# The first token norm of a window-attention and token-attention kernel, with its centring on TensorE and image 1's columns in the next block

### Which function is being tuned?

```python
x = x + _L0_conv_ref(_gn(x), ...)            # window attention, projected, added to x
t = _to_tokens(x)                             # 16 x 3136 x 32
t = t + _L1_attn_ref(_ln_t(t), ln_w, ln_b)
...
def _ln_t(v, eps=1e-05):                      # the first token norm
    m = jnp.mean(v, axis=-1, keepdims=True)
    s = jnp.var(v, axis=-1, keepdims=True)
    return (v - m) / jnp.sqrt(s + eps)

def _L1_attn_ref(x, ln_weight, ln_bias):
    xn = x / jnp.maximum(jnp.linalg.norm(x, axis=-1, keepdims=True), 1e-12)
    sim = jnp.einsum('bnd,bmd->bnm', xn, xn) / TEMP
    sim = jax.nn.softmax(sim, axis=-1)
    sim = sim + jax.nn.softmax(sim, axis=-2)
    x_neg = jnp.einsum('bnm,bmd->bnd', sim, x)
    y = x - SCALE * x_neg
    ...
```

### What was edited?

The last row of the window attention is projected and added in two halves of its columns, its peak is subtracted on VectorE, its denominators are copied ahead of its numerators, and VectorE takes part of the copies. The centring of the norm becomes an fp32 product with a constant matrix (identity less 1/32 within each group of 32 channels), which stands where the plain transposes stood; the plain transposes follow into other banks. ScalarE squares the centred values straight from PSUM, VectorE sums them by banks and scales them from PSUM. Only image 0's parts are transposed in this block, by two engines that share the evictions; image 1's are finished, transposed and evicted among the first jobs of the next block, where GpSimd also turns the unit vectors back into normed ones.

```diff
+    centre = np.eye(128, dtype=np.float32) - (group[:, None] == group[None]).astype(np.float32) / C
...
@@ SyncE, first block
+            sp.dma_start(centre[:], d["c_centre"]).then_inc(ld_centre, 16)
-            sp.wait_ge(left_ev, IMAGES * len(PC))
-            for a, b in ((1, 0), (0, 1), (2, 2)):
-                sp.dma_start(right[1][b * C:(b + 1) * C, 0:N], left[1][a * C:(a + 1) * C, 0:N]).then_inc(res["right_in"], 16)
@@ GpSimd, first block
-            for u in range(UNITS):
+            for u in range(UNITS - 1):
...
-            for i in range(IMAGES):
-                pool.tensor_tensor(un[:, i], un[:, i], dev[:, i * TILES:(i + 1) * TILES, None].broadcast_to([128, TILES, C]), ALU.mult)
@@ TensorE, first block
+                if u == UNITS:
...
+                    idle_products(pe, ps_qk[0][:], ident16, 4)
...
-            idle_products(pe, ps_qk[0][:], ident16, 4)
-            project(NROW - 1)
-            idle_products(pe, ps_qk[0][:], ident16, 3)
-            pe.wait_ge(x1_done, NROW)
+            turn(UNITS - 1)
+            project(LAST - 1)
+            idle_products(pe, ps_qk[0][:], ident16, 1)
+            attend(UNITS - 1)
+            project_half(0)
+            pe.wait_ge(o_ev, 4 * UNITS - 4)
             idle_products(pe, ps_qk[0][:], ident16, 5)
+            project_half(1)
+            idle_products(pe, ps_qk[0][:], ident16, 2)
+            pe.wait_ge(x1_done, NROW + 1)
+            idle_products(pe, ps_qk[0][:], ident16, 2)
...
-                    end = pe.transpose(t_banks[k][:, (t - t0) * 128:(t - t0 + 1) * 128], flat[:, t:HFULL:HT], ident)
+                    end = pe.matmul(t_banks[k][:, (t - t0) * 128:(t - t0 + 1) * 128], flat[:, t:HFULL:HT], centre[:], start=True, stop=True)
+                end.then_inc(un_mm, 1)
...
+            for k, (t0, t1) in enumerate(TC):
+                for t in range(t0, t1):
+                    end = pe.transpose(part_banks[1][k][:, (t - t0) * 128:(t - t0 + 1) * 128], flat[:, t:HFULL:HT], ident)
                 end.then_inc(tt_mm, 1)
...
@@ ScalarE, first block
+            def outputs(x):
...
+                if x == UNITS - 2:
+                    order = order[0:2]
+                if x == UNITS - 1:
+                    order = ((den, 0), (den, 1), (num, 0), (num, 1))
...
+                if u == UNITS:
+                    act.wait_ge(x1_done, LAST - 1)
+                    pack(range(0, (LAST - 1) * WIN), 0, HW)
...
+            outputs(UNITS - 2)
+            turned_out(UNITS - 1)
             act.preload_act_table_set(SQRT_SET)
+            outputs(UNITS - 1)
...
+            for k in range(len(TC)):
+                act.wait_ge(un_mm, k + 1)
+                act.activation(sq[:, 4 * C * 4 * k:4 * C * 4 * (k + 1)], t_banks[k], ACT.Square).then_inc(ln_a, 1)
...
+            act.activation(length[:], ssq[:], ACT.Sqrt, scale=1 / XSCALE ** 2).then_inc(ln_a, 1)
+            act.activation(sd[:], ssq[:], ACT.Sqrt, bias=eps[:], scale=1 / C).then_inc(ln_a, 1)
             act.preload_act_table_set(EXP_LN_SET)
+            columns_out(0)
+            act.wait_ge(unit_done, 1)
+            for k in (0, 2):
+                act.copy(parts[0][:, :, k, :], un[:, 0]).then_inc(hi_done, 1)
+            columns_out(1)
+            columns_out(2)
+            act.wait_ge(unit_done, 2)
+            act.copy(parts[1][:, :, 0, :], un[:, 1]).then_inc(hi_done, 1)
+            for k, side in ACT_PARTS:
+                act.wait_ge(part_mm, 2 * k + side + 1)
+                act.copy(*part_out(k, side)).then_inc(part_ev, 1)
@@ VectorE, first block
+                if u == UNITS - 1:
+                    dve.wait_ge(max_done, UNITS)
+                    s = prob[:, b % 2].rearrange("p w h k -> p (w h) k")
+                    dve.tensor_tensor(s, s, peak[:, b % 2, :, None].broadcast_to([P2, NWIN * 2, L]), ALU.subtract).then_inc(sub_last, 1)
...
+            divide_half(0)
+            add_row(LAST - 1)
...
+            divide_half(1)
+            add_half(0)
+            add_half(1)
...
-            dve.tensor_reduce(total[:], by_token(t_tm[:]), AX.X, ALU.add).then_inc(ln_v, 1)
...
+                dve.tensor_reduce(ssq[:, 16 * k:16 * (k + 1)], by_token(sq[:, 512 * k:512 * (k + 1)]), AX.X, ALU.add).then_inc(ln_v, 1)
...
             for i in range(IMAGES):
-                dve.tensor_tensor(unit[:, i], un[:, i], wide(scale, i), ALU.mult).then_inc(unit_done, 1)
-            for i in range(IMAGES):
-                dve.wait_ge(hi_done, (1, 3)[i])
-                dve.tensor_tensor(parts[:, i, :, 1, :], unit[:, i], parts[:, i, :, 0, :], ALU.subtract).then_inc(lo_done, 1)
-                dve.tensor_copy(parts[:, i, :, 3 - i, :], parts[:, i, :, 0, :]).then_inc(hi_copy, 1)
+                for k, (t0, t1) in enumerate(TC):
+                    dve.tensor_tensor(un[:, i, 0:2 * HT].rearrange("p (h t) c -> p h t c", h=HALVES)[:, :, t0:t1],
+                                      t_banks[k].rearrange("p (t h b c) -> p h t b c", h=HALVES, b=IMAGES, c=C)[:, :, :, i],
...
+            dve.wait_ge(unit_done, 2)
+            dve.wait_ge(hi_done, 1)
+            dve.tensor_tensor(parts[0][:, :, 1, :], un[:, 0], parts[0][:, :, 0, :], ALU.subtract).then_inc(lo_done, 1)
+            dve.tensor_copy(parts[0][:, :, 3, :], parts[0][:, :, 0, :]).then_inc(hi_copy, 1)
+            for k, side in DVE_PARTS:
+                dve.wait_ge(part_mm, 2 * k + side + 1)
+                dve.tensor_copy(*part_out(k, side)).then_inc(part_ev, 1)
@@ second block: SyncE, TensorE, VectorE, GpSimd
+            sp.wait_ge(left1_ev, len(PC))
+            for a, b in ((1, 0), (0, 1), (2, 2)):
+                sp.dma_start(right[1][b * C:(b + 1) * C, 0:N], left[1][a * C:(a + 1) * C, 0:N]).then_inc(right_in, 16)
...
             for j, (kind, n, c) in enumerate(JOBS):
                 run(j)
+                if 1 <= j <= 3:
+                    for k in ((0, 1), (2,), (3,))[j - 1]:
+                        turn_left(k)
+                if j == 4:
+                    pe.wait_ge(left1_ev, len(PC))
...
-                    if JOB["s", i, s] <= j - 2 and j >= i * (NS + 5):
+                    if JOB["s", i, s] <= j - 2 and j >= (4, NS + 5)[i]:
...
+            dve.tensor_tensor(parts1[:, :, 1, :], un[:, 1], parts1[:, :, 0, :], ALU.subtract).then_inc(parts_in, 1)
+            dve.tensor_copy(parts1[:, :, 2, :], parts1[:, :, 0, :]).then_inc(parts_in, 1)
+            dve.reciprocal(inv_sd[:], sd[:]).then_inc(sd_done, 1)
...
+            for k, (t0, t1) in enumerate(PC):
+                dve.wait_ge(left1_mm, k + 1)
+                n0, n1 = 128 * t0, min(128 * t1, N)
+                dve.tensor_copy(left[1][0:3 * C, n0:n1], turn_bank(k)[:, 0:n1 - n0]).then_inc(left1_ev, 1)
...
+            pool.wait_ge(parts_in, 1)
+            pool.wait_ge(back_done, 2)
             for i in range(IMAGES):
+                pool.tensor_tensor(un[:, i], un[:, i], spread(back, i), ALU.mult).then_inc(un_done, 1)
```

More of the change, by code:

```diff
@@ L173, in window_attention @@
         prob_t = sb("a_prob_t", [P2, 2, NWIN, P2])
[L175 to L179, removed]
+        centre = sb("a_centre", [128, 128])
+        sq = sb("a_sq", [128, HT * 4 * C + IMAGES * C])
+        parts = [sb("a_parts0", [128, TILES, 4, C], F16), res["parts1"]]
+        ssq, length, scale = (sb(f"a_tok{i}", [128, IMAGES * TILES]) for i in range(3))
+        sd, longest = res["sd"], res["longest"]
+        eps = sb("a_eps", [128, 1])
         ps_qk = [ctx.enter_context(nc.psum_tensor(f"a_ps_qk{i}", [128, 512], F32)) for i in range(2)]
@@ L359, in project, with project_half @@
                 pe.matmul(ps_v[:, 0:ROW], w_p[:], o_row[:], start=True, stop=True).then_inc(p_mm, 1)
+            def project_half(half):
+                pe.wait_ge(norm_done, NROW + half)
+                if half:
+                    pe.wait_ge(x1_done, LAST)
+                cols = slice(half * ROW // 2, (half + 1) * ROW // 2)
+                pe.matmul(last_banks[half][:, 0:ROW // 2], w_p[:], o_row[:, cols], start=True, stop=True).then_inc(p_mm, 1)
             pe.wait_ge(qk_ready, 2)
             queries_keys(0)
-            for u in range(UNITS + 2):
+            for u in range(UNITS + 1):
                 n, b = divmod(u, STRIPS)
@@ L411, in _ @@
-            idle_products(pe, ps_qk[0][:], ident16, 7)
-            for step, count in ((2, 3), (3, 4), (4, 7), (5, 2), (7, 2), (8, 1), (9, 2), (11, 3)):
+                    end = pe.matmul(t_banks[k][:, (t - t0) * 128:(t - t0 + 1) * 128], flat[:, t:HFULL:HT], centre[:], start=True, stop=True)
+                end.then_inc(un_mm, 1)
+            for m, at in ((centre, 0), (ident, IMAGES * C)):
+                for h in range(HALVES):
+                    s = slice(h * IMAGES * C, (h + 1) * IMAGES * C)
+                    end = pe.matmul(tail_bank[h * HTAIL:(h + 1) * HTAIL, at:at + IMAGES * C], flat[s, HFULL:HN], m[s, s], start=True, stop=True)
@@ L418, in _ @@
             for i in range(IMAGES):
[L419 to L435, removed]
```

(192 more changed lines are left out.)

109 lines of the change are left out of this document (63 added, 46 removed).

### What did one profiled run look like?

One profiled execution on the slowest core, in us unless ns is written; L12 is line 12 of the kernel. 1 busy time (PEld: TensorE's weight loads), 2 busy tenths in 40 slices (PEclk: granted clock), 3 DMA queues, 4 the chain that ended last, 5 costly groups with the idle time before them and its releaser, 6 DMA issues. The chain is left out here.

```text
span 478.7 us, 8562 instructions; the slowest of 8 cores (473.2 to 478.7 us)
## 1 busy us (share of the span) xinstructions
PE 415.5 (87%) x3474; PEld 178.3 (37%) x3474; DVE 348.0 (73%) x421; ACT 333.1 (70%) x561; POOL 58.5 (12%) x61
## 2 busy tenths in 40 slices
PE   0599999979758898889999999998999999787695
PEld 0378777843412222222323332332233333222353
DVE  2575768845912541455699999999999999998562
ACT  2329769663658998999999888886989897212511
POOL 0575443210361000000000000000000000000000
PEclk9999999958969999999999999999999999999767
DMA  6000000000020000000000000000000000000001
GB/s 171 0 0 3 2 1 1 1 1 0 1 52 1 1 1 0 4 0 3 2 2 1 3 1 1 1 1 1 2 1 1 1 1 1 1 0 0 2 2 70
DMA packets 1890, 4.11 MB, mean 9 GB/s; under 512 B 553, under 2 KB 985, under 8 KB 1850
## 3 DMA queue, kind: packets, MB, share of 16 engines
q1 hardware_dynamic: 1306, 2.89, 2.1%
q10 hardware_dynamic: 544, 0.66, 0.5%
HBM read 2.06 MB, written 0.84 MB: 6 GB/s over the span
## 5 line engine op out<-in xcount | busy, mean ns | idle before, releaser
L1266 DVE SCALAR_TENSOR_TENSOR b_wid<-b_prob 128x3136 f16<-128x3136 f32 (+1 forms) x50 | 168.2, 3417 | 3.6 <-ACT b_prob L1183 3.6
L1183 ACT ACTIVATE b_prob<-b_psum 128x784 f32<-128x784 f32 (+1 forms) x200 | 152.6, 827 | 22.9 <-PE b_psum L1004 11.7
L1083 PE MATMUL b_psum<-b_prob,b_u_sc 128*32 128x384 f32 (+3 forms) x800 | 86.2, 506 | 1.8 <-ACT b_y_out L1214 1.1
L1004 PE MATMUL b_psum<-right,left 99*128 99x392 f16 (+1 forms) x400 | 85.2, 332 | 1.5 <-ACT b_prob L1183 1.3
L1173 ACT ACTIVATE b_wid<-b_psum 128x1088 f32<-128x1088 f32 (+12 forms) x72 | 73.1, 1026 | 7.9 <-PE b_psum L1013 7.3
L1013 PE MATMUL b_psum<-right,left 96*128 96x512 f16 (+8 forms) x188 | 48.1, 363 | 15.8 <-ACT b_wid L1173 9.7
L1004 PEld LDWEIGHTS b_psum<-right,left 99*128 99x128 f16 (+1 forms) x400 | 30.4, 98 | 81.0 <-ACT b_prob L1183 65.5
L927 DVE TENSOR_TENSOR b_e_sum<-b_wid,b_e_sum 128x1344 f32<-128x1344 f32 (+12 forms) x16 | 17.6, 1120 | 27.5 <-ACT b_wid L1173 27.4
L1528 POOL MEMSET gate<- 96x64 f32 x1 | 0.1, 148 | 296.3 <-POOLq L839 296.3
L927 DVE TENSOR_TENSOR b_prob<-b_wid,b_prob 128x1344 f32<-128x1344 f32 (+12 forms) x16 | 17.6, 1119 | 25.7 <-ACT b_wid L1173 25.6
L1013 PEld LDWEIGHTS b_psum<-right,left 96*128 96x128 f16 (+1 forms) x188 | 13.2, 99 | 59.8 <-ACT b_wid L1173 41.8
(11 more groups left out here) (279 smaller groups left out, 468.2 us busy)
## 6 DMA issues: line engine op xcount, KB each, us to landing
a_x_cm<-x SPq DMA_DIRECT2D x1, 784.0 KB, 7.5
right<-left SPq DMA_DIRECT2D x3, 196.0 KB, 3.3
w_sb<-w SPq DMA_DIRECT2D x2, 256.0 KB
out<-d_o_all SPq DMA_DIRECT2D x1, 512.0 KB, 2.7
pack<-c_pack ACTq DMA_DIRECT2D x1, 374.0 KB, 9.3
out<-d_o_all SPq DMA_DIRECT2D x1, 288.0 KB, 3.0
b_col_dram<-b_row_sb SPq DMA_DIRECT2D x14, 1.5 KB
pack<-c_pack ACTq DMA_DIRECT2D x1, 131.0 KB, 7.3
```

Of the source, the lines that this page charges most:

```text
L1004: end = pe.matmul(out[:, a, :], left[i][0:rows, t * 128:t * 128 + m], right[i][0:rows, n0 + a * h:n0 + (a + 1) * h], start=True, stop=True)
L1083: end = pe.matmul(y_banks[q * C:(q + 1) * C, k, 0:w], u_sc[0:m, i, t, :], group_columns(prob[n % P_BUFS][0:m], q, k), start=t == 0, stop=F ...
L1183: act.activation(prob[n % P_BUFS][0:m, c * GR:(c + 1) * GR].rearrange("p (a n) -> p a n", a=2), bank_of(JOB["p", n, c])[0:m, :, 0:CH], ACT ...
L1266: dve.scalar_tensor_tensor(wid[n % W_BUFS][0:m, 0:N], p, PSCALE * C1 / C2, p, ALU.add, ALU.mult, accum_out=w_sum[0:m, n:n + 1]).then_inc(w ...
```

### How long did it take before?

| what | before |
|---|---|
| time, median | 480.66 us (lowest 480.17) |
| the profiled execution's own time | 480.54 us |
| its span on the slowest core | 478.7 us |
| spans of the 8 cores | 473.2 to 478.7 us |
| busy PE, DVE, ACT, POOL | 415.5, 348.0, 333.1, 58.5 us |
| mean granted clock of that core | 0.955 |

### Faster or slower?

The kernel now needs 3.7% less time.

The changed kernel takes 463.35 us (median; 462.02 to 463.76) against 480.42 us before: a ratio of 0.963, with a 95% interval of 0.9609 to 0.9651, so 17.1 us less. The forecast was 468.5 us with a range of 463.5 to 473.5; the median is faster than the range allows by 0.15 us, and its four runs lie on both sides of that bound. The kernel before was run several times, with medians from 480.42 to 480.77 us; runs in a slower state of the chip (508 us and above) are left out. The profiled execution took 463.46 us, with spans of 457.3 to 461.6 us; the page is that of core 6, which is the slowest.

What follows compares the result with a forecast made beforehand. Nothing overlaps where the change acts, and the score stage behind is bound by ScalarE, so savings move the end one for one: 480.7 − 13.6 + 1.5 gives 468.5 us, range 463.5 to 473.5.

Steps and rivals of the forecast that it cites:

- last row of the window attention: End of first block: halves, denominators first and copies shared with VectorE end packing near 106.9, not 111.17; 4.3 us gained.
- the norm: First block, packing's end to second scaling's end: 13.1 us falls to 8.4 with fp32 centring products; 4.7 us gained.
- the hand-over: Between blocks, last evicted column to the next block's first product: no gain forecast, 0 us.
- the parts with their columns: End of first block: one image instead of two, evicted by two engines, takes 5.0 us, not 9.6; 4.6 us gained.
- the next block's first jobs: Second block: image 1's remainder, transposes and evictions, with column sums held back to the fifth job, cost 1.5 us.
- The loss that I feared: Second block: evictions stretched fourfold by GpSimd delay fifth job and column sums 10 us; ends at 484.7 us.
- the clock as a risk only: TensorE at half clock from 99.6 to 104; if that lasts through the products, they cost 3 us more.

### Why was the prediction wrong: the hand-over was counted as a loss?

The direction was right, and two of the three stretches that were to get shorter, the last row of the window attention and the parts with their columns, did so as forecast or by a little more. The time was missed, 463.35 us where 468.5 us was forecast (its terms add up to 468.6) with 463.5 as the lower end, because of two steps, which err in opposite ways: on the profiled cores the next block's first jobs and the hand-over to it (from the last evicted column to its first product) gave 7.0 us more than forecast, the last row 1.2 more, the norm 3.6 less. That the time is only 5 us off is luck, as the misses cancel in part.

**The main cause of the gain.** More than half of the 17.1 us come from image 1's work, which stood alone between the two blocks and now runs beside the first jobs of the second. With image 1's low parts, transposes, evictions (on ScalarE alone) and the issue of its copies put back at the end of the first block, and all else as changed, the kernel took 472.93 us against 463.35: these alone are worth 9.6 us.

**The step that failed most: the next block was charged 1.5 us for the work moved into it, and the hand-over was put at no gain.** I priced what the moved work would cost where it goes and not what its leaving frees. On the profiled cores two things were freed, 5.5 us in all.
- The three copies of image 1 took SyncE 1.84 us to issue after the last eviction, when all else was done, and no engine entered the second block before that. With their issue alone moved into the second block, in the kernel before, the first product of the second block came 0.64 us behind the last eviction instead of 2.83, and the time fell from 480.77 to 479.01 us.
- In the kernel before TensorE ran nothing from 131.94 to 136.70 us and was granted half its clock (1.2 of 2.4 GHz, 0.50 in the windows) from 136 to 144 us. In the changed kernel the gap is 1.4 us on every core. On five cores, the profiled one among them, the clock stayed at 1.00 and the way from the second block's first product to its tenth exponential took 12.54 us instead of 15.87; on the other three the clock fell for some 3 us and the same way took 14.0. With idle products (their results are not used) across the hand-over, in the kernel before, the three cores that held the clock took 12.45 us, though the column sums were not held back there as in the changed kernel; so the clock makes this gain, and not the order of the sums. Why it falls on one core and not on another with the same gap stays open. The Trainium skill, in "TensorE: Matmul & The Clock Gate", section "Part 1: The HAM clock gate", says that "the default state is throttled, and activity releases the throttle"; the trace agrees for the gap of 4.76 us, with 0.50 behind it and 1.00 again from 146 us on, while TensorE was at work.

The loss that I feared did not come. VectorE evicted image 1's columns in two pairs of 1.28 and 0.99 us, done at 126.68, with GpSimd at work beside it. ScalarE, which does the exponentials, went through these jobs almost without waiting, 11.54 us busy of 12.54.

**The term that was mis-sized the other way: the norm, a gain of 4.7 us forecast and 1.13 measured.** The twelve fp32 products that centre the tokens were put at 3.4 us, by those of another line that cost 0.28 us each; they took 6.7 us, 0.56 each. That line's stationary operand has 98 neighbouring columns; the centring takes every twelfth element of a row, and its weight loads took 370 ns. With neighbouring elements in the same products, which leaves out the order of the tokens, the loads took 192 ns, the twelve 2.9 us, and the time fell from 463.35 to 459.88 us. The Trainium skill, in "SBUF — State Buffer", section "Door 1: The DMA port swizzle", says that SBUF reads at full rate within lines of 16 bytes and that an access that crosses to a new line pays; a step of 48 bytes does so at each element, and these two loads agree with that. How much an access pays is not the same for all: the plain fp32 transposes, with the same step, loaded in 223 ns. The rest of the sum for the norm held: behind the last product, square and sum took 1.5 us (1.2 forecast), roots and reciprocal 1.2 (1.2), scaling 2.4 (2.6).

**The last row of the window attention: a gain of 4.3 us forecast, 5.46 measured.** The forecast had it from halved columns, denominators first and shared copies, and treated the clock as a risk only, though the change has idle products around this row. Thirteen idle products alone, in the kernel before, kept the clock at 1.00 where it had been 0.50, and won 3.0 us in this stretch (the time was 478.18 us against 480.77). So the size was near by luck, as half the mechanism was missed: by difference the halves, the order and the shared copies are left with 2.5 us. They were not run alone.

**The parts and columns: a gain of 4.6 us forecast, 4.61 measured.** One image instead of two, evicted by two engines, took 4.96 us where 5.0 was forecast, on all eight cores. Here size and mechanism were right.

### What carries over to other kernels?

When work is moved out of a serial stretch, price the stretch anew: look at what still stands between the last useful instruction and the next block's first (here 1.84 us of copies being issued), and at the granted clock in the windows behind the gap. Where a granted clock of 0.50 stands on the path, a few idle products ahead of it are a cheap experiment: they won 3.0 us in the last row here, on all eight cores, but at the hand-over they held the clock on three cores of eight and the time fell by 1.1 us only. The price of a product is best taken from a line whose stationary operand has the same access pattern, and not only the same shape.

### What did the runs show of the hardware that I had not expected?

- An fp32 weight load of 128 columns took 370 ns with a step of 12 elements between columns and 192 ns with neighbours, and the fp32 products, two passes each, followed at the pace of the loads: 0.28 and 0.12 us for each pass. The plain fp32 transposes of the changed kernel, with the same step, loaded in 223 ns.
- Three copies took SyncE 1.84 us to issue, and the block could not be left before.
- One gap can cost the clock on one core and not on another: with the same idle products across the hand-over, three of eight cores stayed at 1.00 in the first jobs (12.45 us to the tenth exponential), the others fell to 0.50 for some microseconds (13.99 to 14.05 us). In the changed kernel, with a gap of 1.44 us on every core, five stayed and three fell.
